# A two-layer decoder on eight cores: layer 0's expert rows regrouped into mixed and one-expert units, routing rows loaded to all partitions

## The edit

- The rows of layer 0's experts are put in another order: first rows 128 to 175 of all sixteen experts (768 rows, six units with rows of several experts each), then rows 0 to 127 of each expert (sixteen units of one expert each). The number of slots, units and weight bytes stays.
- Only the six mixed units get their routing weights by the matmul with `picked`, which shrinks from 11 to 3 slots (704 to 192 KB).
- For the sixteen others the routing table's sixteen rows (16 x 256 float32) are stored to DRAM once and loaded back in four transfers of four rows each, every row to all 128 partitions (4 x 512 KB written to SBUF). They are issued on the queue of the weights, one behind each of the loads of slots 4 to 7; the store, and a wait for its end, stand ahead of the first. VectorE multiplies by the row in SBUF, and its gating step writes to PSUM for these units, not to SBUF.
- In the attention of layer 1 both tiles' transpositions come behind both cumulative sums, then both output products; heads 13 to 15 of the convolution ahead, which stood in three places (the last behind the last output product), go in one run between the first and the second sum. VectorE's complex product is cut in two, and for the first tile its second half comes behind the second tile's norms.
- Tap 0 of layer 1's convolution (the skip term, one addition of 16 x 1) goes from VectorE in unit 0 of layer 0's attention to ScalarE in unit 1.

```diff
@@ -459,11 +459,11 @@
     def zero_delay(self, pool):
...
-    def add_skip(self, dve):
-        dve.wait_ge(self.kernel_loaded, 32)
+    def add_skip(self, act):
+        act.wait_ge(self.kernel_loaded, 32)
         first = self.delayed[:, P:P + 1]
-        dve.tensor_tensor(first, first, self.skip[:, :], ALU.add).then_inc(self.skip_added, 1)
+        act.activation(first, first, ACT.Identity, bias=self.skip[:, 0:1]).then_inc(self.skip_added, 1)
...
         sp.wait_ge(self.zeroed, 1)
@@ -882,6 +882,8 @@
                 probs_hi(m - 1)
...
                 copy_qk(m + 1)
+            if m == 1:
+                ahead.add_skip(act)
             exps(m)
...
                 copy_qk(m + 1)
@@ -1083,7 +1085,6 @@
                 take_projected(m + 2)
...
                 split_out(0)
-                ahead.add_skip(dve)
             if 1 <= m < M - 2:
...
         row_max(M - 1, range(0, 2))
@@ -1246,13 +1247,38 @@
 class RoutingTable:
+    MIXED = Layer0.experts * (Layer0.width - P) // HIDDEN
+    LOADS = 4
+    EACH = Layer0.experts // LOADS
     def __init__(self, core, ctx):
         self.core = core
-        self.picked = core.sbuf(ctx, "picked", [P, Layer0.routed_slots, HIDDEN], U16)
-        self.loaded, self.cell_cleared, self.cell_set = core.sems("table_", "loaded cell_cleared cell_set")
+        self.picked = core.sbuf(ctx, "picked", [P, self.MIXED, HIDDEN], U16)
+        self.loaded, self.cell_cleared, self.cell_set, self.rows_stored = core.sems(
+            "table_", "loaded cell_cleared cell_set rows_stored")
+        self.rows_loaded = core.sems("table_", " ".join(f"rows_loaded{k}" for k in range(self.LOADS)))
...
         sp.dma_start(self.picked[:, :, :], self.core.dram["pick0"]).then_inc(self.loaded, 16)
+    def mixed(self, slot):
+        return slot < self.MIXED
+    def expert(self, slot, c):
+        return (slot - self.MIXED) * NC + c
+    def store_rows(self, sp, wholeT):
+        rows = wholeT[Layer0.whole:Layer0.whole + Layer0.experts, :]
+        sp.dma_start(self.core.dram["weight_rows"], rows).then_inc(self.rows_stored, 16)
+        sp.wait_ge(self.rows_stored, 16)
+    def load_rows(self, sp, spread, k):
+        rows = bass.AP(self.core.dram["weight_rows"].tensor, k * self.EACH * T, [[0, P], [1, self.EACH * T]])
+        sp.dma_start(spread[:, k * self.EACH:(k + 1) * self.EACH, :].rearrange("p e t -> p (e t)"), rows).then_inc(
+            self.rows_loaded[k], 16)
+    def rows_ready(self, dve, slot, c):
+        dve.wait_ge(self.rows_loaded[self.expert(slot, c) // self.EACH], 16)
...
@@ -1338,6 +1364,7 @@
         cell = core.cell
...
         wholeT = core.sbuf(ctx, tag + "wholeT", [P, T])
+        spread = core.sbuf(ctx, tag + "spread", [P, cfg.experts, T])
...
@@ -1398,7 +1425,7 @@
             last.then_inc(sig.in_done, 1)
         def unit_weights(slot, c, R, n):
-            if routed(slot):
+            if table16.mixed(slot):
                 wait_from(pe, sig.h_done, n - 1)
...
                           start=True, stop=True).then_inc(sig.spread_done, 1)
@@ -1583,10 +1610,10 @@
             q = n % 2
...
             if cfg.biased:
-                gated = m if routed(slot) else h
+                gated = m[0:R, q, :] if table16.mixed(slot) else ps_c[q][0:R, 0:T] if routed(slot) else h[0:R, q, :]
                 if not routed(slot):
                     wait_from(dve, sig.h_lo, n - L - 1)
-                dve.scalar_tensor_tensor(out=gated[0:R, q, :], in0=ps_u(n, R), scalar=consts.bias[0:R, slot, 1, c:c + 1],
+                dve.scalar_tensor_tensor(out=gated, in0=ps_u(n, R), scalar=consts.bias[0:R, slot, 1, c:c + 1],
                                          in1=s[0:R, q, :], op0=ALU.add, op1=ALU.mult).then_inc(sig.gated, 1)
...
                 wait_from(dve, sig.h_lo, n - L - 1)
@@ -1597,9 +1624,14 @@
         def weigh_unit(slot, c, R, n):
...
             dve.wait_ge(sig.gated, n + 1)
-            dve.wait_ge(sig.spread_done, n + 1)
             wait_from(dve, sig.h_lo, n - L - 1)
-            dve.tensor_tensor(h[0:R, q, :], m[0:R, q, :], ps_c[q][0:R, 0:T], ALU.mult).then_inc(sig.h_done, 1)
+            if table16.mixed(slot):
+                dve.wait_ge(sig.spread_done, n + 1)
+                gated, weights = m[0:R, q, :], ps_c[q][0:R, 0:T]
+            else:
+                table16.rows_ready(dve, slot, c)
+                gated, weights = ps_c[q][0:R, 0:T], spread[0:R, table16.expert(slot, c), :]
+            dve.tensor_tensor(h[0:R, q, :], gated, weights, ALU.mult).then_inc(sig.h_done, 1)
...
             if b == 0:
@@ -1657,6 +1689,11 @@
     def sync(sp):
...
             ring.load(sp, slot + 4)
+            if cfg.biased and slot < table16.LOADS:
+                if slot == 0:
+                    sp.wait_ge(sig.cellT_done, 2)
+                    table16.store_rows(sp, wholeT)
+                table16.load_rows(sp, spread, slot)
...
@@ -1745,14 +1782,12 @@
         sum_values(0)
...
         fill(1)
-        turn(0)
-        fill(2)
         sum_values(1)
         add_input(1)
-        project_out(0)
-        turn(1)
-        project_out(1)
-        fill(3)
+        for b in range(B):
+            turn(b)
+        for b in range(B):
+            project_out(b)
...
@@ -1794,12 +1829,10 @@
         fill(0)
...
         fill(1)
-        copy_products(0)
-        fill(2)
-        copy_products(1)
-        core.save_sum(act, phase + 1, 0, ps_o[0][:, 0:D])
-        fill(3)
-        core.save_sum(act, phase + 1, 1, ps_o[1][:, 0:D])
+        for b in range(B):
+            copy_products(b)
+        for b in range(B):
+            core.save_sum(act, phase + 1, b, ps_o[b][:, 0:D])
...
         pool.wait_ge(core.x_added, phase * B)
@@ -1834,13 +1867,16 @@
             dve.tensor_tensor(by_frequency(qk[:, b, D:2 * D]), by_frequency(ps_kv[b][:, 0:D]), by_head(b, 1),
...
-        def multiply(b):
+        def multiply_straight(b):
             dve.wait_ge(sum_done, b + 1)
...
             dve.tensor_tensor(straight[:, b, :, IC], q[:, :, RC], c[:, :, IC], ALU.mult)
+        def multiply_crossed(b):
+            q, c = by_chunk(qk[:, b, 0:D]), by_chunk(ps_c[b][:, 0:D])
             dve.scalar_tensor_tensor(out=crossed[:, b, :, RC], in0=q[:, :, IC], scalar=-1.0, in1=c[:, :, IC], op0=ALU.mult,
...
             dve.tensor_tensor(crossed[:, b, :, IC], q[:, :, IC], c[:, :, RC], ALU.mult).then_inc(pp_done, 1)
@@ -1851,10 +1887,12 @@
         scale_values(0)
...
         norms(1, QUERIES)
-        multiply(0)
+        multiply_straight(0)
         invert(1)
         scale_values(1)
-        multiply(1)
+        multiply_crossed(0)
+        multiply_straight(1)
+        multiply_crossed(1)
         for b in range(B):
...
             core.variance_of_sum(dve, b, ps_o[b][:, 0:D])
@@ -1954,8 +1992,7 @@
             Place((4, 5), heads=range(4, 5)), Place((4, 5), heads=range(5, 6)), Place((4, 5), heads=range(6, 7)))
...
                Place((4, 5)), Place((4, 5)))
-IN_ATTENTION1 = (Place((7, 5), heads=range(10, 13)), Place((7, 5), heads=range(13, 14)), Place((7, 5), heads=range(14, 15)),
-                 Place((7, 5), heads=range(15, 16)))
+IN_ATTENTION1 = (Place((7, 5), heads=range(10, 13)), Place((7, 5), heads=range(13, 16)))
 IN_EXPERTS1 = (4, 0, 2, 0, 0)
@@ -2043,13 +2080,20 @@
                 f1.vector(dve)
+def hidden_order(cfg):
+    of_expert = np.arange(cfg.experts * cfg.width).reshape(cfg.experts, cfg.width)
+    return np.concatenate([of_expert[:, P:].reshape(-1), of_expert[:, :P].reshape(-1)])
 def pick(cfg):
     one_in_bfloat16 = 0x3F80
-    table = np.zeros((P, cfg.routed_slots, HIDDEN), np.uint16)
-    for s in range(cfg.routed_slots):
+    table = np.zeros((P, RoutingTable.MIXED, HIDDEN), np.uint16)
+    for s in range(RoutingTable.MIXED):
         for r in range(HIDDEN):
-            e = (s * HIDDEN + r) // cfg.width
+            e = hidden_order(cfg)[s * HIDDEN + r] // cfg.width
             table[e:cfg.parts * cfg.experts:cfg.experts, s, r] = one_in_bfloat16
...
@@ -2117,11 +2161,12 @@
         full = by_slot(v, cfg).reshape((cfg.slots, NC, P) + v.shape[1:])
...
-    w1, w3 = (np.concatenate([a["L0_ffn_" + n].reshape(-1, D), a["L0_ffn_ws" + n[1]]]) for n in ("w1", "w3"))
-    w2 = np.concatenate([a["L0_ffn_w2"].transpose(0, 2, 1).reshape(-1, D), a["L0_ffn_ws2"].T])
+    order = hidden_order(Layer0)
+    w1, w3 = (np.concatenate([a["L0_ffn_" + n].reshape(-1, D)[order], a["L0_ffn_ws" + n[1]]]) for n in ("w1", "w3"))
+    w2 = np.concatenate([a["L0_ffn_w2"].transpose(0, 2, 1).reshape(-1, D)[order], a["L0_ffn_ws2"].T])
     out["L0_in"] = np.concatenate([hidden_first(w1, Layer0), hidden_first(w3, Layer0)], -1)
     out["L0_out"] = by_chunk(w2, Layer0)
-    b13 = np.stack([by_chunk(np.concatenate([a["L0_ffn_b" + n].reshape(-1), a["L0_ffn_bs" + n]]), Layer0)
+    b13 = np.stack([by_chunk(np.concatenate([a["L0_ffn_b" + n].reshape(-1)[order], a["L0_ffn_bs" + n]]), Layer0)
                     for n in "13"], 2)
...
```

(1 more changed line is left out.)

## What the kernel has to compute

```python
x = x + _L0_attn_ref(_layernorm(x), ...)                 # 16 heads, causal softmax
x = x + _L0_xattn_ref(_layernorm(x), ..., ctx, ctx, 8)    # long convolution by FFT
x = x + _L0_ffn_ref(_layernorm(x), ...)                   # 16 experts, 6 of them per token, and a shared one
x = x + _L1_attn_ref(_layernorm(x), ...)                  # DFT of each head, cumulative sum, inverse DFT
x = x + _L1_xattn_ref(ctx, ctx, _layernorm(x), ...)       # long convolution of k*v, times q
x = x + _L1_ffn_ref(_layernorm(x), ...)                   # 8 experts, 2 of them per token

# layer 0's experts: E = 16, hidden width H = 176, shared width HS = 352
scores = xf @ gate_w.T
probs = softmax(scores)
_, idx = top_k(probs + gate_b, 6)
cw = sum_k weights[t, k] * onehot(idx)[t, k, e]           # cw[t, e]: 0 for an expert not chosen
for e in experts:
    h = silu(xf @ W1.T + B1) * (xf @ W3.T + B3)           # [tokens, 176]
    y = y + cw[:, e, None] * (h @ W2.T + B2)
z = silu(xf @ ws1.T + bs1) * (xf @ ws3.T + bs3) @ ws2.T + bs2

# layer 1's attention
qf, kvf = l2_normalize(fft(q)), l2_normalize(fft(kv))
values = ifft(qf * cumsum(kvf, axis=1)).real
return values @ W_o.T

# layer 1's convolution: out = y + kv * D, where y is kv convolved with ssm_kernel
```

## Where the time went without the edit

| | before |
|---|---|
| time, median of 3 | 215.32 us (214.6 to 215.81) |
| the profiled execution: its time, and its span | 215.42 us, 213.0 us (cores 212.3 to 213.0) |
| granted TensorE clock, mean of each core | 0.999 to 1.0 |
| TensorE busy | 200.7 us (94%) |
| VectorE busy | 154.4 us (72%) |
| ScalarE busy | 129.3 us (61%) |
| GpSimd busy | 141.2 us (66%) |
| DMA | 29.95 MB, mean 141 GB/s; the highest of 40 slices 312 GB/s |
| a slot's input weights (512 KB), issue to landing | 4.3 us, median of 21 |
| a slot's output weights (256 KB), issue to landing | 4.8 us, median of 21 |
| `picked` (704 KB), issue to landing | 15.0 us |
| chain that ended last | PE 68%, DVE 9%, POOL 8%, DMA 4%, ACT 4%, issue 3% |

### One profiled run, no edit

How to read it: one execution, slowest core, us unless ns; L and a number is a source line. 1 busy time by engine, 2 the same in 40 slices (tenths; PEclk the granted TensorE clock), 3 DMA queues, 4 the chain that set the end, 5 groups by cost and what they waited for, 6 DMA issues and landing times.

```text
span 213.0 us, 4526 instructions; the slowest of 8 cores (212.3 to 213.0 us)
## 1 busy us (share of the span) xinstructions
PE 200.7 (94%) x1507; PEld 184.9 (87%) x1507; DVE 154.4 (72%) x398; ACT 129.3 (61%) x322; POOL 141.2 (66%) x163
## 2 busy tenths in 40 slices
PE   7789789999999999999999999999997999999994
PEld 6478679999888898998999999999785789999993
DVE  1695987966757399664988899985495857488844
ACT  2436587778887730557667775678753448665630
POOL 1105779798795799895977787766542663677731
PEclk9999999999999999999999999999999999999999
DMA  6995448919750688035444565554440003251001
GB/s 122 279 286 146 149 138 220 312 54 286 227 201 3 182 160 229 35 131 170 144 152 148 180 205 183 177 152 151 148 145 5 0 0 146 77 170 60 0 2 49
DMA packets 14423, 29.95 MB, mean 141 GB/s; under 512 B 2208, under 2 KB 7488, under 8 KB 14272
## 3 DMA queue, kind: packets, MB, share of 16 engines
q1 hardware_dynamic: 14400, 29.66, 47.2%
HBM read 29.37 MB, written 0.29 MB: 139 GB/s over the span
## 4 chain that ended last, share of the span: by engine, by line
PE 68%; DVE 9%; POOL 8%; DMA 4%; ACT 4%; issue 3%; SPq 2%; DVEq 0%; POOLq 0%; ACTq 0%
PE bank L122 16%; PE bank L123 15%; PE bank L124 15%; DMA a_w_raw<-in_L_attn_in 4%; POOL c_pairs L1193 4%; PE bank L728 2%; PE bank L695 1%; PE bank L1708 1%; PE bank L1913 1%; PE bank L698 1%; PE bank L696 1%; PE bank L1403 1%; ACT a_pr L857 1%; PE bank L721 1%; PE bank L290 1%
## 5 line engine op out<-in xcount | busy, mean ns | idle before, releaser
L138 POOL TENSOR_TENSOR f_h_l<-f_h,f_h_h 128x256 fp32r<-128x256 f32 x39 | 32.6, 836 | 25.7 <-ACT f_h_h L134 25.7
L122 PE MATMUL bank<-f_xT_h,in_h 128*128 128x256 f32 (+1 forms) x164 | 46.3, 282 | 0.0
L123 PE MATMUL bank<-f_xT_l,in_h 128*128 128x256 f32 (+1 forms) x164 | 46.1, 281 | 0.0
L124 PE MATMUL bank<-f_xT_h,in_l 128*128 128x256 f32 (+1 forms) x164 | 46.1, 281 | 0.0
L138 POOL TENSOR_TENSOR in_l<-in_raw,in_h 128x512 fp32r<-128x512 f32 x26 | 34.5, 1329 | 2.5 <-ACT in_h L134 1.6
L134 ACT ACTIVATE in_h<-in_raw 128x1024 fp32r<-128x1024 f32 x21 | 22.2, 1057 | 17.7 <-PE bank L124 17.7
L122 PEld LDWEIGHTS bank<-f_xT_h,in_h 128*128 128x128 f32 (+1 forms) x164 | 30.8, 188 | 0.0
L123 PEld LDWEIGHTS bank<-f_xT_l,in_h 128*128 128x128 f32 (+1 forms) x164 | 30.8, 188 | 0.0
L124 PEld LDWEIGHTS bank<-f_xT_h,in_l 128*128 128x128 f32 (+1 forms) x164 | 30.8, 188 | 0.0
L122 PE MATMUL bank<-out_h,f_h_h 128*128 128x256 f32 (+1 forms) x82 | 25.1, 306 | 0.7 <-issue 0.4
L138 DVE TENSOR_TENSOR out_l<-out_raw,out_h 128x512 fp32r<-128x512 f32 x16 | 24.2, 1514 | 0.2
(11 more groups left out here) (233 smaller groups left out, 575.5 us busy)
## 6 DMA issues: line engine op xcount, KB each, us to landing
in_raw<-in_L_in SPq DMA_DIRECT2D x21, 512.0 KB, 4.3
out_raw<-in_L_out SPq DMA_DIRECT2D x21, 256.0 KB, 4.8
a_w_raw<-in_L_attn_in SPq DMA_DIRECT2D x3, 768.0 KB, 6.6
a_wo_raw<-in_L_attn_out SPq DMA_DIRECT2D x4, 512.0 KB, 5.3
taps_sb<-in_taps SPq DMA_DIRECT2D x1, 2048.0 KB, 12.3
taps_sb<-delayed SPq DMA_DIRECT2D x1, 1408.0 KB, 13.4
a_w_raw<-in_L_attn_in SPq DMA_DIRECT2D x3, 256.0 KB, 5.3
picked<-in_pick SPq DMA_DIRECT2D x1, 704.0 KB, 15.0
```

Of the source, the lines that this page charges most:

```text
L122: pe.matmul(out, lh, rh, start=start, stop=False, **more)
L123: pe.matmul(out, lh, rl, start=False, stop=False, **more)
L124: return pe.matmul(out, ll, rh, start=False, stop=stop, **more)
L138: return eng.tensor_tensor(dst, src, hi.bitcast(F32), ALU.subtract)
```

## On the chip

The edit hardly moved the run time (-0.45%).

| | before | after |
|---|---|---|
| time, median | 215.59 us (20 runs) | 214.70 us (20 runs) |
| ratio after to before, 95% interval | | 0.9955 (0.9942 to 0.9967) |
| profiled execution: time, span of the slowest core | 215.42, 213.0 us | 215.49, 213.7 us |
| TensorE busy | 200.7 us (94%) | 201.1 us (94%) |
| chain that ended last | PE 68%, DMA 4% | PE 64%, DMA 10% |

What follows compares the result with a forecast made beforehand. The prediction took TensorE as the bound in layer 0's experts and the second tile as ending last in layer 1's attention. Terms: 2.0 - 0.2 + 0.3 = 2.1 us, so 215.3 - 2.1 = 213.2 us, range 212.1 to 215.0.

Steps and rivals of the forecast that it cites:

- Tap 0: Layer 1's convolution: moving this addition off VectorE was taken as off the path, with a gain of 0.
- The step that failed: Layer 0's experts: unit 6's rows and the weights arrive in time, a 512 KB transfer landing in 4.3 us.
- The other side that was named: Row transfers queued before weights, behind an awaited store, delay first weights or unit 6's rows 3 to 4 us: 216.8 us; slower 0.07.
- The matmuls: Layer 0's experts: sixteen of 22 spreading matmuls leave TensorE, 16 x 0.125 = 2.0 us gained.
- a deduction for VectorE: Layer 0's experts: VectorE's share of a unit rises from 0.90 to about 0.96, barely fitting; 0.2 us taken back.
- Layer 1's attention: Two crossed operations of the first tile leave the second tile's path; its last statistics come about 0.3 us earlier.

## Looking back

### Why the forecast was too large

**The main cause.** The change takes 16 matmuls from TensorE and pays with 2 MB of row transfers (the routing rows, loaded to all partitions), which delay the experts' weights by up to 4.2 us of waiting on some cores, while the time is that of the slowest core. With the four transfers left out (the units then multiply by a tile that lies in SBUF anyway) and everything else kept the kernel took 212.1 us (ratio 0.985 to before) and its cores ended within 1.0 us of one another in the profiled execution; with them it takes 214.7 us (0.9955) and the cores spread over 3.5 us. They cost 1.0%, 2.2 us.

**The step that failed** was "neither the rows nor the weights should be late". It compared an average (115 GB/s of rows on top of 159 to 186) with the highest rate seen anywhere (312 GB/s), and took a row transfer of 512 KB to land in 4.3 us as one of weights does. Three things were wrong with it. First, the average hides how the transfers are bunched: two row transfers and slot 5's weights, 1.8 MB, were issued within 1.3 us, and the last of those weights took 10.8 us to land on the slowest core. Even with a separate address for each partition a row transfer landed in 8.8 us (median, core 6) and not in 4.3. Second, 512 KB of rows aren't 512 KB of weights: 128 partitions read the same 16 KB, and such a transfer landed in 10.5 us, with the DMA engines busy 0.87 to 1.01 of the time at 164 to 184 GB/s. With the same bytes and packets read from an address of their own for each partition, out of the weights' tensor, the kernel took 213.3 us (0.9885): 0.7% of the 1.0% is due to the source. That the shared address is what makes it slow is the likely reading; that the rows were written just before isn't ruled out. Third, it reckoned with one core where eight do this at once: the fastest core gained 1.9 us in the mean over the runs, the slowest 0.7. A stall that falls on another core each time is lost in a trace of one core and in a mean, but is paid in full by the slowest.

That the 1.9 us come near the forecast 2.1 is luck: 0.5 to 0.9 us of them are from an operation that the forecast put at 0 (tap 0, below).

What the Trainium skill's page "HBM Reference" states under Specifications, that the two cores of a pair share the bandwidth of their memory and each gets about 358 GB/s when both stream, would make the bytes a price by themselves: by it the stretch has to stay under that rate on each core. The trace bears this out only in part: the stalled core moved up to 346 GB/s in a window of 2 us, but core 3 moved 392 in one. The part of the cost that is left with separate addresses (0.3%) fits, but its interval overlaps with none. Why reads of the same rows are slow no run here shows.

**The other side that was named**, weights made late by the rows on their queue, for a time of 216.8 us, had the mechanism right in part, and slower was given 0.07. It took the place on the queue, behind a store that is waited for, as part of the cause. That isn't so: with slot 5's weights issued ahead of the store they were in time on every core, slots 6 and 7 waited instead, and the kernel took 214.3 us (0.9953), the same as the change. Nor did the row tables themselves come late.

**The matmuls.** The forecast put the sixteen at 2.0 us, 1.8 after a deduction for VectorE, which it feared would become the bound. Without the transfers, core 1 took 36.9 us from gating unit 6 to gating the last one, and 38.3 before: 1.4 us, as on all eight cores from the first unit to the last. The term was 0.4 us too high. Twice, from 107.2 to 115.9 and on to 124.7 us, four units took 8.8 us, and the four behind them 8.5, where before they took 8.9 to 9.1. In each of the first two stretches TensorE now comes to wait once (timeline of the kernel without the transfers, core 1; TensorE, then GpSimd):

```profile
110.66 0.28 PE L124 MATMUL bank<-f_xT_h,in_l 128*128 128x256 f32 x1
111.07 0.36 PE L122 MATMUL bank<-out_h,f_h_h 128*128 128x256 f32 x1
```

```profile
107.96 1.29 POOL L138 TENSOR_TENSOR in_l<-in_raw,in_h 128x512 fp32r<-128x512 f32 x1
109.22 1.06 POOL L514 TENSOR_TENSOR ahead_y<-ctxR_sb 128x256 f32<-128x256 f32 x1
110.24 0.73 POOL L138 TENSOR_TENSOR f_h_l<-f_h,f_h_h 128x256 fp32r<-128x256 f32 x1
```

The next matmul starts 0.41 us after the one ahead of it, not 0.12; this gap and one at 119.6 us make up about 0.6 us with the slower start behind each. The matmul needs both parts of unit 6's hidden values. ScalarE's part was there at 108.56 us. GpSimd's part, `f_h_l`, stood behind a split of weights and a product for the convolution ahead and ended at 110.97 us; TensorE's weight load follows at 111.04. At the second gap the times are 119.74 and 119.81. Once GpSimd's products for the convolution are over, the four units take 8.5 us. That a bound engine which gets 5% faster meets the next one was the right worry; by the trace it was GpSimd's order there, not VectorE's load. No run moved that order, so what it would bring isn't shown.

**Layer 1's attention.** The forecast took two VectorE operations of the first tile off the second tile's path, for 0.3 us. Measured 0.24, on every core: right in size, and the trace shows the operations in the wait for the second sum, which fell from 0.79 to 0.44 us. No run put this part back alone.

**Tap 0** of layer 1's convolution, an addition of 16 x 1 that went from VectorE to ScalarE, was put at 0, as off the path. That was wrong in the change's favour: it held VectorE for 1.53 us, until a GpSimd instruction of 2.43 us had ended, and with tap 0 put back alone the kernel took 215.5 us (1.0001) where the change takes 214.7 (0.9955). So tap 0 brings about 1.0 us by the ratios and 0.5 to 0.9 us by the start of layer 0's experts. The Trainium skill has the rule in "SBUF — State Buffer", section "SBUF: two separate sides": a VectorE operation with two SBUF inputs and a GpSimd operation that reads SBUF lock one pair of ports for a whole instruction, and the second waits for all of it. The trace agrees to 0.01 us (24.49 and 24.48 on core 1, and as closely on the seven others). The row with 1.53 us could be read before the change was made.

**The clock.** With tap 0 on VectorE, in 15 of 32 counted runs (11 of 22 before, 4 of 10 with it put back alone) one core or more had a mean granted clock of 0.992; with it on ScalarE in 1 of 41. An estimate: 0.8% under full over 213 us is 3.4 us at half the clock, about as long as core 6 of the change spent there behind its stall (112.3 to 115.7 us). In the runs without such a core the tap put back costs 0.7 us and the whole change gains 0.5. So rarer drops of the clock go with the move of tap 0, and are about 0.3 of the 0.9 us that the change gains in the mean of the counted runs; the forecast had no term for them. What sets them off in the kernel before stays open, as its profiled execution has none.

**The sum as it came out.** By the mean of the cores over all counted runs the books close: 212.62 us before, 210.06 without the transfers, so 2.6 us gained, against 1.4 (matmuls) + 0.24 (attention) + 0.9 (layer 0's experts start earlier, mostly tap 0) = 2.5; the transfers give 1.5 back, to 211.52. By the slowest core, which is the time, it is 213.47, 210.32 and 212.81: 3.15 gained and 2.5 given back. That the slowest core gains 0.6 us more than the mean when the transfers are out is in the main the clock again: before it lay 0.85 us above the mean, but 0.45 in the runs without a clock of 0.992, and 0.26 without the transfers.

### What to carry to other kernels

A broadcast from DRAM to all partitions was dear for its bytes here, where eight cores did it at once: price it by a transfer of that form, and compare the DMA share with the GB/s, not the GB/s with a peak seen elsewhere. On eight cores look at the spread of the spans, and at each core's granted clock, before believing one core's trace, since a delay that falls on another core each time is paid in full by the slowest. And look for tiny operations with long durations: they wait for something, and moving them can be worth as much as the main part of a change (with tap 0 put back alone the change gained nothing, 1.0001).

### What the runs showed of the hardware

- A transfer of 512 KB whose 128 packets of 4 KB read the same 16 KB of DRAM landed in 10.5 us (median, core 6), with a separate source for each partition in 8.8 us, both among the same weights' loads; weights alone landed in 4.3 us before. While row transfers were in flight core 6's DMA engines were busy 0.87 to 1.01 at 164 to 184 GB/s. From 97 to 100 us the median packet took 166 to 329 ns by core with the shared source, 159 ns with separate ones.
- A VectorE addition of 16 x 1 with both inputs in SBUF took 1.53 us beside a GpSimd product, and 0.28 us as an activation on ScalarE.
- After a stretch with 8 matmuls in 2 us TensorE's granted clock was 0.57 of full in the next four us, and 0.93 over 115 to 120 us; the other cores, with shorter waits, kept 0.999 or more as a mean.
